# Nine square roots as a power of one half on GpSimd in place of Sqrt on ScalarE, in a feed-forward, attention, feed-forward block

## The diff under test

The function `roots` moves from ScalarE's list to GpSimd's, where it raises `root_in` to a tile that holds 0.5 everywhere. The nine calls stand at new places, in GpSimd's order of work.

```diff
+        halves = sb("halves", [P, 2, TILES])
...
         @block.scalar
         def _(act):
-            def roots(n, rows, tiles):
-
-                act.wait_ge(root_asked, n + 1)
-                act.activation(root_out[:, 0:rows, tiles], root_in[:, 0:rows, tiles], ACT.Sqrt).then_inc(root_done, 1)
...
-            roots(0, 2, slice(0, TILES))
...
             store_y(0, CHUNKS - 1)
-            roots(1, 1, slice(0, TILES))
...
-            roots(2, 1, tiles_of(0))
             normalise_xa(0)
-            roots(3, 1, tiles_of(1))
             normalise_xa(1)
-            roots(4, 1, tiles_of(2))
             normalise_xa(2)
-            roots(5, 1, tiles_of(3))
...
-            roots(6, 2, slice(2 * TPC, TILES))
             normalise_first(0)
...
             gelus(1, 1)
-            roots(7, 2, slice(0, 2 * TPC))
             squares(1, 1)
...
             store_y(1, 3)
-            roots(8, 1, slice(0, TILES))
...
         @block.gpsimd
...
-            pool.wait_ge(consts_ready, 5)
+            pool.memset(halves[:, :, :], 0.5).then_inc(consts_ready, 1)
+            pool.wait_ge(consts_ready, 6)
+
+            def roots(n, rows, tiles):
+
+                pool.wait_ge(root_asked, n + 1)
+                pool.tensor_tensor(root_out[:, 0:rows, tiles], root_in[:, 0:rows, tiles], halves[:, 0:rows, tiles],
+                                   ALU.pow).then_inc(root_done, 1)
+
+            roots(n=0, rows=2, tiles=slice(0, TILES))
...
             sum_squares(0)
+            roots(n=1, rows=1, tiles=slice(0, TILES))
+            for r in range(CHUNKS):
+                roots(n=2 + r, rows=1, tiles=tiles_of(r))
             pool.wait_ge(y_turned, CHUNKS)
             pool.memset(yT[:, :], 0.0).then_inc(yT_cleared, 1)
...
             for s in range(ROT, UNITS):
                 slot(PAIRS - 1, s)
+                if s == UNITS - 1:
+                    roots(n=6, rows=2, tiles=slice(2 * TPC, TILES))
+            roots(n=7, rows=2, tiles=slice(0, 2 * TPC))
             sum_squares(1)
+            roots(n=8, rows=1, tiles=slice(0, TILES))
```

## The program it belongs to

```python
def _layernorm(x, axis=-1, eps=1e-05):
    m = jnp.mean(x, axis=axis, keepdims=True)
    v = jnp.var(x, axis=axis, keepdims=True)
    return (x - m) / jnp.sqrt(v + eps)

def _ternary_linear(x, w):
    alpha = jnp.mean(jnp.abs(w))
    w_q = jnp.sign(w) * (jnp.abs(w) > 0.5 * alpha)
    rms = jnp.sqrt(jnp.sum(x * x, axis=-1, keepdims=True)) / jnp.sqrt(d)
    return jnp.einsum('bsd,fd->bsf', x / (rms + 1e-8), w_q)

def ffn(x):                                  # 128 -> 512 -> 128
    return _ternary_linear(gelu(_ternary_linear(x, w_up)), w_down)

def attn(x):                                 # 16 heads of 64, causal
    sim = 50 * tanh(q @ k.T / 8 / 50)
    return softmax(where(causal, sim, -max)) @ v  # then Wo

x = x + 0.5 * ffn(_layernorm(x))
x = x + attn(_layernorm(x))
x = x + 0.5 * ffn(_layernorm(x))
```

## The kernel as it stood

| | before |
|---|---|
| median of 3 runs | 758.35 us (757.56 to 759.22) |
| the profiled execution: its time, its span | 758.06 us, 756.3 us |
| TensorE matmul, busy | 704.2 us (93%) |
| ScalarE, busy | 596.7 us (79%) |
| VectorE, busy | 593.6 us (78%) |
| GpSimd, busy | 269.3 us (36%) |
| ScalarE loads of function tables, all | 10 of 1.28 us |
| ScalarE roots | 9 of 0.19 to 0.23 us |

### Its profile

The page is one execution under the profiler, slowest core; times in us unless marked ns, Lnnn a source line. Parts: engine busy times, 40 slices in busy tenths (PEclk is TensorE's granted clock), DMA queues, the critical chain, the costliest instruction groups (busy, mean ns, idle before and its releaser), DMA issues.

```text
span 756.3 us, 13993 instructions
## 1 busy us (share of the span) xinstructions
PE 704.2 (93%) x4554; PEld 360.1 (48%) x4554; DVE 593.6 (78%) x911; ACT 596.7 (79%) x678; POOL 269.3 (36%) x207
## 2 busy tenths in 40 slices
PE   2795999999999999999999999999999999999675
PEld 2472544554454444444444444444454455444354
DVE  5987777885889687877787878877786789678986
ACT  3756978789887988798879887988798878997852
POOL 3420333424343334324342344244324332634231
PEclk9966999999999999999999999999999999999966
DMA  3000000000000000000000000000000000000001
GB/s 98 0 12 0 2 1 15 2 1 1 14 0 0 0 14 0 0 0 9 5 0 0 3 10 0 0 3 10 0 0 3 0 0 0 0 1 1 0 1 55
DMA packets 9525, 4.98 MB, mean 7 GB/s; under 512 B 672, under 2 KB 9376, under 8 KB 9504
## 3 DMA queue, kind: packets, MB, share of 16 engines
q1 hardware_dynamic: 8832, 4.20, 2.0%
q10 hardware_dynamic: 672, 0.52, 0.2%
HBM read 3.67 MB, written 1.05 MB: 6 GB/s over the span
## 4 chain that ended last, share of the span: by engine, by line
PE 83%; DVE 13%; ACT 2%; issue 1%; DMA 1%; POOL 0%; DVEq 0%; SPq 0%; POOLq 0%; ACTq 0%
PE psum L451 30%; PE psum L432 29%; PE psum L380 8%; PE psum L386 4%; PE psum L411 4%; PE psum L406 3%; DVE psums L1004 2%; DVE hs L863 1%; DVE hs L862 1%; DVE stats L814 1%; DVE Qs L863 1%; DVE X L890 1%; PE psum L333 1%; DVE xn L844 1%; DMA X<-in_L_attn_x_dram 1%
## 5 line engine op out<-in xcount | busy, mean ns | idle before, releaser
L654 ACT ACTIVATE clamped<-psum 128x1024 f32<-128x1024 f32 (+1 forms) x320 | 274.5, 889 | 86.0 <-PE psum L432 85.8
L1004 DVE TENSOR_TENSOR psums<-psums,probs 128x1024 f32<-128x1024 f32 (+3 forms) x240 | 256.6, 1069 | 66.0 <-POOL psums L780 53.6
L451 PE MATMUL psum<-probs,V 128*64 128x512 f32 (+3 forms) x1280 | 264.6, 535 | 0.0
L432 PE MATMUL psum<-Qs,K 64*128 64x512 f32 (+3 forms) x1920 | 236.2, 377 | 0.5 <-ACT clamped L654 0.4
L432 PEld LDWEIGHTS psum<-Qs,K 64*128 64x128 f32 x1920 | 158.7, 184 | 133.2 <-issue 57.8
L780 POOL TENSOR_TENSOR psums<-psums,probs 128x1024 f32<-128x1024 f32 x48 | 114.3, 2381 | 282.9 <-DVE psums L1004 282.9
L674 ACT ACTIVATE probs<-clamped 128x2048 f32<-128x2048 f32 x96 | 183.9, 1916 | 8.5 <-ACT clamped L654 1.3
L773 POOL TENSOR_TENSOR probs<-probs,causal 128x256 f32<-128x256 f32 x128 | 121.3, 954 | 118.5 <-ACT probs L665 117.6
L451 PEld LDWEIGHTS psum<-probs,V 128*64 128x64 f32 x1280 | 87.3, 137 | 142.1 <-issue 130.0
L665 ACT ACTIVATE probs<-clamped 128x1024 f32<-128x1024 f32 (+3 forms) x128 | 93.9, 734 | 0.0
L380 PE MATMUL psum<-xaT,WT 128*64 128x512 f32 x256 | 69.1, 621 | 1.0 <-DVE xaT L964 1.0
(11 more groups left out here) (110 smaller groups left out, 505.9 us busy)
## 6 DMA issues: line engine op xcount, KB each, us to landing
X<-in_L_attn_x_dram SPq DMA_DIRECT2D x4, 256.0 KB, 5.2
out_dram<-X SPq DMA_DIRECT2D x4, 256.0 KB, 2.4
raw_qkv<-in_L_attn_Wq_dram SPq DMA_DIRECT2D x8, 64.0 KB, 1.8
raw_qkv<-in_L_attn_Wk_dram SPq DMA_DIRECT2D x8, 64.0 KB, 1.9
raw_qkv<-in_L_attn_Wv_dram SPq DMA_DIRECT2D x8, 64.0 KB, 2.0
raw_o<-in_L_attn_Wo_dram SPq DMA_DIRECT2D x8, 64.0 KB, 1.9
w_up_nat<-in_L_ffn_w_up_dram ACTq DMA_DIRECT2D x1, 256.0 KB, 4.0
w_dn_nat<-in_L_ffn_w_down_dram ACTq DMA_DIRECT2D x1, 256.0 KB, 4.8
```

The lines of the kernel that those rows point to most:

```text
L432: last = pe.matmul(S(slot)[:, a, off:CH], K1[rows, kp, P * jt:P * (jt + 1)], Qs[rows, qp, CH * c + off:CH * (c + 1)], start=(n == 0), stop ...
L451: last = pe.matmul(o, V[:, jt, DH * a:DH * (a + 1)], probs[:, u % PBUF, a, off:CH], start=first, stop=last_one)
L654: act.activation(clamped[:, u % CBUF, :, off:CH], S(u % 2)[:, :, off:CH], ACT.Tanh, scale=SCALE / SOFTCLAMP).then_inc(clamp_done, 1)
L1004: dve.tensor_tensor(total, total, new, ALU.add).then_inc(summed, 1)
```

## Forecast, written ahead of the run

TensorE, 93% busy over the span, owns the untouched middle; roots cost by the waits they end in the feed-forward parts. Terms +1.7, +0.7, +0.7, +0.4, -0.4, +0.7 sum to +3.8: 762.2 us, between 757.5 and 774.

## Measured

Slower: a run takes 2.3% more time than it did.

| | before | after |
|---|---|---|
| median | 757.95 us (4 runs) | 775.85 us (4 runs, 774.25 to 776.34) |
| the profiled execution: its time, its span | 758.06 us, 756.3 us | 776.34 us, 774.6 us |
| TensorE matmul, busy | 704.2 us | 704.9 us |
| ScalarE, busy | 596.7 us | 587.8 us |
| VectorE, busy | 593.6 us | 594.4 us |

The ratio is 1.0233, with a 95% interval of 1.0209 to 1.0257: the kernel became slower by 17.9 us. ScalarE is relieved of 8.9 us and GpSimd loaded with 21, and neither sum is the difference.

What follows compares the result with a forecast made beforehand.

Steps and rivals of the forecast that it cites:

- the price of the power: On GpSimd, estimated at twenty steps of 2.9 ns an element: 0.9 us for 16 elements, 1.85 for 32.
- first root: At the start, GpSimd takes 1.85 us from about 11.15, then turns w_down ternary, ending at 17.8 against 16.08: +1.7 us.
- second: Second root, in the first feed-forward: took 0.22 us on ScalarE and had no slack; costs +0.7 us.
- last: Last root, in the second feed-forward: costs the same as the second root, +0.7 us.
- seventh: Root at the end of attention, ahead of the final normalisation, with some 0.5 us of slack: +0.4 us.
- yT: Its clearing moves behind the small roots ahead of attention: 1.7 us comes back, about 1.3 is lost near 69; -0.4 us.
- sums of squares: In the second feed-forward they now wait for a root and meet VectorE's splits: +0.7 us.
- the five lost loads of Sqrt: ScalarE loses five table loads of 1.28 us but sits idle around them; Gelu still needs one on the path.
- The four small roots ahead of attention: Four roots of 4 elements on GpSimd, claimed to hide behind the update on VectorE.
- The forecast's way to a faster kernel: Power near GpSimd addition's price, first root under 0.3 us, yT 0.4 back, Gelu load joins first: 757.0 us; faster 0.12.

## Review

### Why the prediction was right in its direction and wrong in its size

The forecast was 762.2 us, 3.8 us slower than before, between 757.5 and 774. It was slower, but by 17.9 us. The main cause of the measured outcome is the duration of the power itself. The kernel went from 757.95 to 775.85 us, and with a product in the place of the power (so that no root is taken), everything else left where the change put it, it took 763.46 us: 12.4 of the 17.9 us are the power's duration, nearly all of it at roots that something waits for. Another 2.6 us come of a load of ScalarE's function table that lost its place in idle time, shown by adding one useless Sqrt (773.21 us). With the product and that Sqrt together the kernel took 760.55 us, 1.0024 (1.0011 to 1.0036) times the kernel before; this rest of near 2 us is put down to the order of GpSimd's work, which was read from the trace and not tested by itself.

- **The step that failed: the price of the power.** No row priced a power on GpSimd, and the forecast had taken twenty times the 2.9 ns that an element of a wide subtraction cost there, as an estimate: 0.9 us for 16 elements and 1.85 for 32. Measured: 2.92 and 5.72 us, and 1.01 for 4. That is three times the estimate: for 16 and 32 some 180 ns an element, sixty times the subtraction's price. The upper end of the range, 774 us, had allowed for 2 to 3 us per 16 elements. With the measured durations the forecast's own sum is: first root 11.15 + 5.72 + 4.8 = 21.7 against 16.08, +5.6; second +2.7; last +2.7; seventh 2.9 - 0.5 = +2.4; yT -0.4; sums of squares +0.7; together 13.7, or 772.1 us. So the waits that it named were the right ones, and the price that went into four of them was three times too small; even so, the sum stays 3.8 us short of the 775.85 measured, and the missing term that follows is 2.6 us of that.
- **The term that was missing: the load for Exp.** The forecast counted the five lost loads of Sqrt as worthless, since ScalarE idled around them (six were lost, ten before and four after). It did not ask what the last of them ahead of attention prepared. The load for Sqrt had forced a later load ahead of the first Tanh, which served Exp as well, in idle time. Without it, the table in place since Gelu serves Tanh, and the load comes between Tanh and Exp, where TensorE waits for the next Tanh: 1.28 us of load cost 2.6. TensorE idled 1.43 us there (0.41 with the useless Sqrt) and then ran for some 3 us at a granted clock of 0.51, where it had been 1.00. The Trainium skill, "ScalarE: Activation LUTs", section "Table sets: the hidden batching unit", says that exp and tanh share one set and sqrt lies in another; the trace agrees, one load ahead of Tanh serves both. The Trainium skill, "ScalarE: Activation LUTs", section "What ACT_TABLE_LOAD costs", gives about 1283 ns for the load itself and about 2.66 us for a whole switch with a drain. The trace agrees on the load, 1.28 us for each; the first Exp began 1.43 us later behind its Tanh than in the kernel before.
- **The first root: right in its mechanism.** The forecast had the work on w_down waiting behind it on GpSimd, for +1.7 us. With that root alone back on ScalarE the kernel took 769.94 us: 5.9 us came back.
- **The four small roots ahead of attention hide behind VectorE's update: right but for a little.** Only the last of the four was waited for, 0.34 us. With powers for these four and the eighth root alone, and Sqrt for the others, the ratio to the kernel before was 0.9994 (0.9976 to 1.0012), with the 1.7 us from the clearing of yT in it.
- **The clearing of yT behind the small roots: half right.** The forecast had 1.7 us won at its old place and 1.3 lost at the new one. The 1.7 us came back: the operation that took 1.86 us beside it took 0.17. The 1.3 us were not lost: the reciprocal and the shift that follow took 0.18 and 0.16 us beside it.
- **The sums of squares behind the eighth root: right in kind, too small.** Forecast +0.7, for additions that now meet VectorE's splits. With the product and the useless Sqrt the second feed-forward is longer by 2.4 us, where VectorE's casts and subtractions took 1.5 to 1.6 us beside GpSimd's additions and 0.42 and 0.69 by themselves; no run moved the additions alone.
- **The forecast's way to a faster kernel did not come about.** It needed a power at the price of an addition, and Gelu's load joining the first load of the kernel. A product did cost only 0.22 us, but the power is not one, and Gelu's load stayed where it was.

### What to carry to other kernels

Before an operation moves to another engine, its price there has to be known for this operation, not for the engine: on GpSimd a product and a power of the same 16 elements took 0.22 and 2.92 us. A slow small operation costs little where its reader is busy anyway (7 us of powers at such places left the kernel at 0.9994 of the time before, with 1.7 us won elsewhere in it), and costs its whole length where the reader stands waiting, and again where the next work in its own queue is awaited. When a function leaves ScalarE, follow the table that each later function will find: fewer loads can be slower, if a load that stood in idle time moves onto the path.

### What the runs showed of the hardware

**A power of 16 elements did not hold VectorE up.** Timeline of VectorE in the kernel after, while GpSimd took the eighth root from 728.48 to 731.39:

```profile
728.50 0.48 DVE L865 CAST Qs<-probs 128x512 fp32r<-128x512 f32 x1 [0.16 <-DVE root_in L829]
729.01 0.69 DVE L866 TENSOR_TENSOR Qs<-probs,Qs 128x512 fp32r<-128x512 f32 x1
729.62 0.42 DVE L865 CAST Qs<-probs 128x512 fp32r<-128x512 f32 x1
```

With a product in place of the power and GpSimd's additions of 512 elements right behind it, the same operations took 1.5 to 1.6 us. The Trainium skill, "GPSIMD Engine Reference", Specifications, says that GpSimd's interfaces to SBUF are shared with VectorE, with contention from VectorE's instructions in a 2-port perf mode or with two inputs in SBUF. Beside the additions the trace agrees (1.64 us for the subtraction, which reads two tiles in SBUF); beside the power, which reads two as well, the same subtraction took 0.69 us and no such loss shows.

**TensorE came back from the seventh root at half its clock.** In the kernel after it idled for 5.93 us there (1.77 before), and then ran the first matmuls of the tail at a granted clock of 0.50, 1.2 GHz, against 1.00, 2.4 GHz, before. The rows give, for a stretch, its length, the busy time of each engine (PE, PEld, DVE, ACT, POOL), the granted clock, DMA share and GB/s; first before, then after:

```profile
701.30:703.90 2.60, 2.52 (x13) 1.00 (x13) 2.37 (x4) 1.85 (x6) 0.00 (x0) 1.00 0.01 3
```
```profile
713.90:718.60 4.70, 4.70 (x13) 1.52 (x13) 3.30 (x7) 3.41 (x6) 0.00 (x0) 0.50 0.00 0
```

The same 13 matmuls took 2.5 and 4.7 us. The long wait for the power isn't shown to be the cause: with Sqrt on ScalarE for this root and powers only for the four small roots and the eighth, TensorE idled for 3.41 us, and these matmuls ran at 0.50 and took 4.7 us as well. The kernel before had its dip earlier, 0.67 on average from 693.00 to 698.00, ahead of the root. Of the 2.2 us, 1.5 had arrived at the next Gelu (a lag of 14.02 us against 12.52 at the seventh root), and part of them did not last: the lag was 15.42 us at the third chunk and 15.62 at the last request, with the sums of squares in it.
